# The five engines' programs and the PSUM banks of a two-layer cross-attention, ordered anew

**Trace summary.** How to read it: one execution, slowest core, us unless ns; L and a number is a source line. 1 busy time by engine, 2 the same in 40 slices (tenths; PEclk the granted TensorE clock), 3 DMA queues, 4 the chain that set the end, 5 groups by cost and what they waited for, 6 DMA issues and landing times.

```text
span 2370.3 us, 86625 instructions
## 1 busy us (share of the span) xinstructions
PE 2200.8 (93%) x32824; PEld 1391.7 (59%) x32824; DVE 1849.0 (78%) x3709; ACT 1707.6 (72%) x2732; POOL 1589.4 (67%) x1056
## 2 busy tenths in 40 slices
PE   7999967999999999999999999999999999999984
PEld 5777744555555555555555555555555555555542
DVE  6856644888888888888888888888888888888873
ACT  4323326788888888888888888888888888888862
POOL 4121225777777777777777777777777777777762
PEclk9999988999999999999999999999999999999997
DMA  9877642444444444444444444444444444444431
GB/s 273 267 230 210 204 132 62 114 121 120 123 119 121 117 121 114 117 121 121 122 122 118 120 121 122 120 123 118 122 120 118 114 116 122 123 120 121 118 93 58
DMA packets 338308, 310.64 MB, mean 131 GB/s; under 512 B 180224, under 2 KB 281856, under 8 KB 337920
## 3 DMA queue, kind: packets, MB, share of 16 engines
q1 hardware_dynamic: 337920, 305.36, 46.1%
HBM read 164.66 MB, written 105.98 MB: 114 GB/s over the span
## 4 chain that ended last, share of the span: by engine, by line
PE 44%; POOL 14%; ACT 13%; issue 8%; DVE 3%; DMA 2%; SPq 1%; ACTq 0%; POOLq 0%; DVEq 0%
PE psum L1013 17%; ACT ef L1211 10%; POOL e L1445 7%; PE psum L1117 7%; PE psum L1099 5%; PE psum L1078 5%; POOL ust L1407 5%; PE psum L1016 3%; POOL al L1412 2%; ACT q_high L1192 2%; PE psum L1082 2%; PE psum L1037 2%; PE psum L1129 2%; DMA rb<-r_dram 1%; PE psum L1052 1%
## 5 line engine op out<-in xcount | busy, mean ns | idle before, releaser
L1445 POOL TENSOR_TENSOR e<-ef,eh 73x1024 f32<-73x1024 f32 x320 | 680.3, 2133 | 201.2 <-PE psum L1129 118.5
L1211 ACT ACTIVATE ef<-psum 73x1024 f32<-73x1024 f32 (+1 forms) x640 | 636.2, 1014 | 72.5 <-PE psum L1082 68.6
L1273 DVE TENSOR_REDUCE mneg<-psum 128x8 f16<-128x616 f32 (+3 forms) x512 | 450.9, 934 | 8.9 <-PE psum L1037 2.3
L1301 DVE TENSOR_TENSOR e<-psum,e 73x1024 f32<-73x1024 f32 x320 | 385.6, 1205 | 10.4 <-PE psum L1117 5.8
L1099 PE MATMUL psum<-ef,values 128*32 128x256 f32 x5120 | 360.1, 386 | 0.5
L1117 PE MATMUL psum<-eh,gram 128*73 128x512 f16 x1280 | 337.7, 386 | 18.7 <-DVE mneg L1273 14.2
L1226 ACT ACTIVATE eh<-ef 73x1024 f16<-73x1024 f32 x320 | 337.4, 1055 | 7.7 <-ACT ef L1211 0.4
L1219 ACT ACTIVATE ust<-psum 128x512 f32<-128x512 f32 x384 | 222.4, 596 | 124.0 <-POOL al L1412 116.2
L1407 POOL TENSOR_TENSOR ust<-ust,rb 128x768 f32<-128x768 f32 x128 | 232.3, 1815 | 104.9 <-DMA rb<-r_dram 104.9
L1412 POOL TENSOR_TENSOR al<-ust,ah 128x768 f16<-128x768 f32 x128 | 210.2, 1642 | 85.5 <-ACT ah L1251 85.5
L1281 DVE SCALAR_TENSOR_TENSOR q_low<-psum,q_high 128x512 f16<-128x512 f32 (+1 forms) x256 | 112.8, 481 | 182.4 <-ACT q_high L1192 182.4
(11 more groups left out here) (188 smaller groups left out, 4815.0 us busy)
## 6 DMA issues: line engine op xcount, KB each, us to landing
rb<-r_dram SPq DMA_DIRECT2D x128, 384.0 KB, 3.8
keys<-k_dram SPq DMA_DIRECT2D x128, 231.0 KB, 4.0
values<-v_dram SPq DMA_DIRECT2D x128, 192.5 KB
ust<-ust SPq DMA_DIRECT2D x512, 48.0 KB, 2.4
v_dram<-vst SPq DMA_DIRECT2D x64, 320.0 KB
out<-outt SPq DMA_DIRECT2D x64, 320.0 KB, 2.3
k_dram<-kst SPq DMA_DIRECT2D x32, 616.0 KB, 4.0
x<-in_x SPq DMA_DIRECT2D x32, 384.0 KB, 5.1
```

Of the source, the lines that this page charges most:

```text
L1211: act.activation(ef[l][0:m, unit_heads(n), :].rearrange("t h s -> t (h s)"), src, ACT.Exp, scale=SM).then_inc(s_exp[l], 1)
L1273: dve.tensor_reduce(dst, o, AX_X, ALU.max, negate=True).then_inc(s_max[l], 1)
L1301: dve.tensor_tensor(rest, banks(l, f"u{k}", 2)[0:m, :, :], rest, ALU.mult).then_inc(s_wr, 1)
L1445: pool.tensor_tensor(e2[0:m, k, :, :], ef[1][0:m, unit_heads(k), :], eh[0:m, unit_heads(k), :], ALU.subtract).then_inc(s_e2, 1)
```

**Starting point.**

- time, median of 3 runs: 2372.46 us (2371.49 to 2372.55)
- profiled execution, its time: 2372.11 us
- profiled execution, its span: 2370.3 us
- PE busy: 2200.8 us, 93%
- DVE, ACT, POOL busy: 1849.0, 1707.6, 1589.4 us
- 1000 to 1500 us: PE, DVE, ACT, POOL busy: 479.50, 417.53, 407.38, 383.39 us
- the same stretch: granted clock: 1.00

**Task.**

```python
# layer 0
q, k, v = x @ Wq.T, ctx @ Wk.T, ctx @ Wv.T            # 20 heads of 16
x = x + softmax(q k / 4) v @ Wo.T + bo
# layer 1: text = ctx[:, :73], ip = ctx[:, 73:]
probs_t = softmax(q k_t / 4)
qsem = l2norm(einsum('bhst,bte->bhse', probs_t, text))
sem = einsum('bhse,bne->bhsn', qsem, l2norm(ip))
probs_ip = softmax(q k_ip / 4 + 0.5 * sem) * mask
x = x + (probs_t v_t + probs_ip v_ip) @ W_out + b_out
```

**Modification.** The lists of all five engines and the banks' uses are replaced. Where steps of PE's list and of the others stand at the other end of the list with a lag one less (`1u2/3` at the head, `1u2/2` at the tail), the sequence is the same. What then differs on PE: the third chunk of layer 0's query (`0q1`) stands behind `n0` and `n1`; `n2` behind `p` and `u0`; `n4` behind `0s0`. On ACT: `1h4` stands behind `0a0` and no longer behind `0t1`; `f` ahead of `0t2`; `1r` and `0r` are later; `h1` ahead of `0q1`. On DVE: `w2` behind `y14`; `0ql1` behind `p`; `tw0` and `d` elsewhere. On POOL `c` stands between `b0` and `b1`. The steps' code is untouched.

```diff
--- before.py
+++ after.py
@@ -128,20 +128,21 @@
 
 ORDER = {
     "pe": """
-        1u2/3 1a1/3 0t1/1 1q0/2 1q1/2 0t2/1 0a0/1 1s0/2 0a1/1 1s1/2 0a2/1 1i/2 1a2/3 1u3/3 1m/2 1u4/3 1t0/2 0q0/0 0q1/0 1n0/3 1n1/3
-        1n2/3 1p/4 1u0/2 1n3/3 1n4/3 0s0/0 1a0/2 0s1/0 1u1/2 1t1/2 1o0/4 1o1/4 1t2/2 0m/0 1y/3 0o0/1 0o1/1 0t0/0""",
+        0t2/1 0a0/1 1s0/2 0a1/1 1s1/2 0a2/1 1i/2 1a2/3 1u3/3 1m/2 1u4/3 1t0/2 0q0/0 1n0/3 1n1/3 0q1/0 1p/4 1u0/2 1n2/3
+        1n3/3 0s0/0 1n4/3 1a0/2 0s1/0 1u1/2 1t1/2 1o0/4 1o1/4 1y/3 1t2/2 0m/0 0o0/1 0o1/1 0t0/0 1u2/2 1a1/2 0t1/0
+        1q0/1 1q1/1""",
     "act": """
-        0t0/1 0t1/1 1h4/3 1a1/3 0t2/1 1f/4 0t3/1 1q0/2 1q1/2 0t4/1 0a0/1 1r/3 0a1/1 0a2/1 1i/2 1a2/3 1m/2 0r/1 1t0/2 1h0/2
-        1t1/2 0q0/0 0q1/0 1h1/2 1g/4 1n/3 1a0/2 0g/1 1t2/2 1t3/2 1h2/2 1t4/2 0m/0 1h3/2""",
+        1q0/2 1q1/2 0t4/1 0a0/1 1h4/3 0a1/1 0a2/1 1i/2 1a2/3 1m/2 1t0/2 1h0/2 1t1/2 0q0/0 1h1/2 0q1/0 0r/1 1g/4 1n/3
+        1r/3 1a0/2 0g/1 1t2/2 1t3/2 1h2/2 0m/0 1t4/2 1h3/2 0t0/0 0t1/0 1a1/2 1f/3 0t2/0 0t3/0""",
     "dve": """
-        1y7/4 1y8/4 1y9/4 1y10/4 1y11/4 1w2/3 1y12/4 1y13/4 1y14/4 1y15/4 1y16/4 1y17/4 1y18/4 1ql0/2 1ql1/2 1tw0/2 1s0/2
-        1s1/2 1s2/2 1s3/2 1tw1/2 1w3/3 0d/1 1w4/3 0ql0/0 0ql1/0 1p/4 1w0/2 0s0/0 0s1/0 0s2/0 0s3/0 1w1/2 0tw0/0 1d/3 0tw1/0
-        1o0/4 1o1/4 1y0/3 1y1/3 1y2/3 1y3/3 1y4/3 1y5/3 1y6/3 0o0/1 0o1/1""",
+        1ql0/2 1tw0/2 1ql1/2 1s0/2 1s1/2 1s2/2 1s3/2 1tw1/2 1w3/3 0d/1 1w4/3 0ql0/0 1p/4 0ql1/0 1w0/2 0s0/0 0s1/0
+        0s2/0 0s3/0 1d/3 0tw0/0 1w1/2 1o0/4 0tw1/0 1o1/4 1y0/3 1y1/3 1y2/3 1y3/3 1y4/3 1y5/3 1y6/3 0o0/1 0o1/1 1y7/3
+        1y8/3 1y9/3 1y10/3 1y11/3 1y12/3 1y13/3 1y14/3 1w2/2 1y15/3 1y16/3 1y17/3 1y18/3""",
     "pool": """
-        1xh/2 1xl/2 1vb/4 1b3/3 0xh/0 1at/4 0xl/0 1b4/3 1c/2 1b0/2 1b1/2 1al/4 0at/1 0al/1 1b2/2 1kb/1""",
+        1at/4 0xh/0 0xl/0 1b4/3 1b0/2 1c/2 1b1/2 1al/4 0at/1 0al/1 1b2/2 1xh/1 1xl/1 1b3/2 1vb/3 1kb/1""",
     "sp": """
-        0x/0 1sh/4 1rl/4 1ps/4 1sl/3 0k/0 0ds/1 1v/2 1pl/4 1c/1 0rw/1 0sh/1 0rl/1 1ds/3 1g/1 1ns/3 1d/3 0v/0 1nl/3
-        1rw/3 1vi/2 1st/4 1ss/2 1k/1""",
+        0x/0 1c/2 1ps/4 0k/0 0ds/1 1pl/4 1v/2 0rw/1 1sl/3 1ds/3 0rl/1 0sh/1 1ns/3 1d/3 1nl/3 1vi/2 1g/1 1st/4 1k/1
+        1rw/3 1rl/3 0v/0 1ss/2 1sh/3""",
 }
 
 FIRST = {}
@@ -149,14 +150,14 @@
 LAST = {}
 
 USES = [
-    "1a1 0a0 1s2 1u3 0q0 0s1 1u1 1t4",
-    "0t2 0t4 1s2 1u3 0q1 0s1 1u1 1t4 0t1",
-    "0t2 0t4 1s1 1i 1u4 1n 0s2 1t2 1t4 0t1",
-    "0t3 0t4 1s1 1a2 1u4 1u0 0s2 1t2 1t4 0t0",
-    "0t3 0t4 1s0 1s3 1t0 1u0 1t3 0m 0t0",
-    "1u2 1q0 1s0 1s3 1t0 1p 1a0 1t3 0o0",
-    "1u2 1q1 0a2 1t1 1p 0s0 0s3 1o0 0o1",
-    "0a1 1m 1t1 1p 0s0 0s3 1o1 1y",
+    "1s0 1s2 1u3 0q0 0s1 1u1 1t4 1a1 1q0",
+    "0t4 1s0 1s2 1u3 0q1 0s1 1u1 1t4 0t1 0t3",
+    "0t4 1s1 1a2 1t0 1n 0s2 1t2 1t4 0t1 0t3",
+    "0t4 1s1 1i 1t0 1u0 0s2 1t2 1t4 0t0 0t2",
+    "0t4 0a2 1u4 1u0 1t3 0t0 0t2",
+    "0a1 1u4 1p 1a0 1t3 0o0 1u2",
+    "1s3 1m 1t1 1p 0s0 0s3 1o0 0m 0o1 1u2 1q1",
+    "0a0 1s3 1t1 1p 0s0 0s3 1o1 1y",
 ]
 
 def step_of(word):
```

**Outcome.** The kernel needs nearly the same time, 0.41% less.

The changed kernel takes 2364.22 us (median of 20 runs, 2356.51 to 2373.82) beside 2373.38 us for the kernel before on the same chips: ratio 0.9959, 95% interval 0.9948 to 0.9971, so 9 us or 0.4% faster. The runs of before lie within 5.7 us (2370.58 to 2376.27, one of 3827.29 us left out), those of after within 17 us. The profiled execution took 2361.01 us, its span is 2359.2 us, 11.1 us less than before.

What follows compares the result with a forecast made beforehand. TensorE was taken to bound the loop; removed waits summed to 0.70 us per batch, 45 us over 64 batches at best. Two thirds, 30 us, gave 2342 us, 8 times in 10 between 2316 and 2368.

Steps and rivals of the forecast that it cites:

- TensorE bounds the loop: Mid-run loop: TensorE busy 479.50 of 500 us; a batch takes about 30.3 us, only about 1.2 us of it idle.
- the two waits for the exponentials: TensorE's products L1078 and L1037 wait for ef; exponentials about half a microsecond sooner remove 0.28 + 0.19 = 0.47 us.
- the wait of the Gram product u1 for the maxima: On TensorE, turning n4 and 0s0 starts layer 0's maxima about 0.5 us sooner; 0.23 us go.
- the wait of layer 1's turned scores t1 for the sums of the attended values: On TensorE, the chain from n0 comes 0.25 us sooner, TensorE 0.23 us sooner; the wait stays about 0.24 us.
- a third of the sum: Part of 0.70 us per batch (45 us) returns as waits on banks or transfers; two thirds, 30 us, are kept.
- the way to the other side: New banks or transfer order add one 0.5 us wait per batch, no gain: 2404 us; slower by over 0.2%: 0.12.

**Why the prediction was wrong.**

The main cause of the outcome: two halves of the change pull against each other. The new lists of ScalarE and VectorE with the new banks take 28 us off; the new transfer list gives 19.5 us back. In it the queue stands until a store of the softmax sums' inverses has landed in DRAM, with the load of layer 0's values and the moves of the numerators behind it. With the old transfer list put back in the changed kernel it took 2344.7 us; as changed it takes 2364.2 us, from 2373.4 us. The values are most of it: with their load alone put back at its old place the changed kernel took 2350.1 us. I had forecast 2342 us, which is close to the kernel without its new transfer list, in part by luck, as the first point shows.

- That TensorE bounds the loop, only its idle time (about 1.2 us per batch) can be won, and the gain is the sum of the waits that go: half right. With the old transfer list a batch fell from 30.59 to 30.15 us, 0.44 us. TensorE's waits in the trace fell by only 0.18 us of it (31.4 to 25.4 us per 33 batches), all its idle time by 0.24 us (1.26 to 1.02 us, between 1000 and 2000 us). The rest was in time that counts as busy, 29.33 to 29.13 us per batch for the same products; what delay lies in it the traces do not show. So the waits that I added up make about 11 of the 29 us, and that the sum came out at 30 us was luck. The Trainium skill, page "Perfetto Trace Analysis", section "Tensor Engine Instruction (MATMUL, LD_WEIGHTS)", says that the end of a matmul in the trace is an estimate and not observed; a busy time that shrinks with the same products fits that.
- That the two waits for the exponentials, 0.47 us per batch, go: right, they went. The reason was half of it. I credited ScalarE's order. Put into the kernel before (2373.4 us), that order by itself gave 2395.2 us, with VectorE's new order 2405.0 us, and with the new banks too 2345.8 us. The larger wait, of layer 0's turned scores, went with VectorE's order; the other, 0.19 us at the scores for the maxima, was still there and went only with the banks. I had read the banks only as a danger, and here they were a condition.
- That the wait of the Gram product u1 for the maxima, 0.23 us, goes through TensorE's order: it went, but it was worth nothing that the time shows. With the old lists of TensorE and GpSimd the wait was still there and the time 2345.8 us; with their new lists it was gone and the time 2344.7 us.
- That the wait of layer 1's turned scores t1 for the sums of the attended values stays at 0.24 us: mis-sized, it was 0.52 us. A residual of 1.6 us now stands on ScalarE ahead of these sums, in a stretch that I had called idle. It takes more than that: with the same residual but TensorE's and GpSimd's old lists the wait was 0.24 us. With the residual moved behind the sums the wait fell to 0.06 us and the kernel still took 2364.3 us; what that is worth with the old transfer list stays open.
- That a third of the sum (0.70 us per batch, 45 us) comes back as new waits and 30 us are left: without the new transfer list the kernel gained 28 to 29 us. One of the new waits is that for q_low, 0.23 us. The share was a guess, and it fitted the engines' part.
- The step that failed: the transfer list had no term in the sum. It was only named in the way to the other side, as one new wait that might come. What could have been read: in the old order the queue waited 0.8 us in 33 batches for the stores of the inverses, because the numerators' four moves (2.5 and 3.2 us of issuing in the trace before) lay between store and load. The new list takes them away from there, and the queue stands 64.8 us in 33 batches. It also puts the values of layer 0, which were issued 2.4 us ahead of layer 1's store, right behind the load that waits for it. Returning that single entry brought 2350.1 us, and putting the numerators ahead of the inverses' loads as well 2343.1 us, a smaller step whose interval overlaps. With the values still behind, the numerators moved forward made it 2438.6 us.

**What to carry to other kernels.**

A list of transfers that one queue issues in order is a program like an engine's: look for each store that is followed by a load of the same data, and for what stands behind it. What is then late can be late in some batches only; shortest and mean length of a batch side by side show it, where totals of waits hide it. And a new order of one engine is not to be costed alone: here the same ScalarE list cost 21 us by itself, and with the VectorE list and the banks made for it the kernel gained 28 us.

**What the runs showed that I had not expected.**

- The way of a store to DRAM and the signal of its landing are uneven: after the second store's issue had ended, the queue stood some 1.3 us in most batches and 3.24 us in one of the longest. With the loads behind it the 20 runs of the changed kernel spread over 17 us; with that wait taken out of the way (numerators ahead, values early) four runs spread over 2.4 us.
- One entry of a list of 24 moved forward by eight places was worth 95 us (2438.6 to 2343.1 us), though it moves the same 192.5 KB per batch at either place.
- The same load takes longer at the late place: from its issue to its landing the values took 2.9 us (median) before and 4.0 us right behind the load of the inverses (384 KB), and 2.8 us again when that one entry was put back.
- The releaser that the trace names can be wrong in a telling way: TensorE's 37.3 us "for ef" in the 2438.6 us kernel went entirely when only the load of the values was moved.
